# An attention and mixture-of-experts layer on one core: four program blocks made one, head outputs loaded earlier, the key-head loop written out

## The edit

The four functions are given one block and one set of eight PSUM banks, so an engine goes on into the next stage as soon as its own work and the semaphores allow. Buffers that stages hand over share places (`pair_raw`, `rows_raw`, `bands`, `left`, `right`). Attention's loads and splits wait for single events of `project`; its loop over the key heads becomes a Python loop of four. The last key head also brings the first two experts' weights and tokens in. `combine` gets four PSUM banks, and its head outputs are loaded at `t + 4` instead of `t + 2`. The sums of the routing scores move from between the shared expert's steps to before the rotation, and the shared expert's rows are stored from ScalarE's queue.

```diff
@@ build
-        project(nc, ins, d, keep)
...
-        attend(nc, ins, d, keep)
...
-        experts(nc, ins, d, keep)
-        combine(nc, ins, d, keep, out)
+        block = ctx.enter_context(nc.Block())
+        early = project(nc, ins, d, keep, block)
...
+        attention = attend(nc, ins, d, keep, block, early, parts, mlp)
+        experts(nc, ins, d, keep, block, early, attention, mlp, mix)
+        combine(nc, ins, d, keep, out, block, mlp, mix)
@@ project
+            for k in range(K):
+                link(v.tensor_tensor(rc, hot(k), score, ALU.mult))
+                link(v.tensor_reduce(wk[:, k, :], rc, AX.X, ALU.add))
+
             dve.wait_ge(pos_ready, 1)
...
-                if g < K // 2:
-                    for k in (2 * g, 2 * g + 1):
-                        link(v.tensor_tensor(rc, hot(k), score, ALU.mult))
-                        link(v.tensor_reduce(wk[:, k, :], rc, AX.X, ALU.add))
@@ attend
         def for_each_head(engine, do):
-            with engine.Fori(0, KV - 1) as j:
-                do(j, True)
-            do(KV - 1, False)
+        for j in range(KV):
+            do(j, j < KV - 1)
@@ attend, SyncE
+        sp.wait_ge(early["wv_ready"], 2)
+        for k in range(4):
+            sp.wait_ge(early["row_stored"][k], 16 * 4)
         with sp.Fori(0, KV) as j:
...
+        for e in range(2):
+            sp.dma_start(mlp["gu_raw"][:, e, :, :], ins["wgu"][e]).then_inc(mlp["gu_loaded"][e], 16)
+        sp.wait_ge(bank_filled, JU * KV - HU + UNITS[0])
+        for e in range(2):
+            sp.dma_start(mlp["dn_raw"][:, e, :, :], ins["wdn"][e]).then_inc(mlp["dn_loaded"][e], 16)
@@ attend, GpSimd
+        pool.wait_ge(early["turned"], 4 * ROPED)
+        pool.wait_ge(early["shared_ready"], NC + 1)
         with pool.Fori(0, KV) as j:
...
+        pool.wait_ge(scores_ready, JU * KV + SCORE_CREDIT)
+        for e in range(2):
+            pool.wait_ge(mlp["gu_loaded"][e], 16)
+            nc.gpsimd.tensor_tensor(whole(mlp["gu_hi"][e]), ...).then_inc(split_hi, 1)
+            pool.wait_ge(split_hi, 24 * KV + e + 1)
+            nc.gpsimd.tensor_tensor(mlp["gu_lo"][e], ...).then_inc(mlp["first_gu"], 1)
@@ attend, the order of the turns: the first tokens are transposed 8 units before the end
+            if not more and u == JU - OPENING:
+                yield ("experts",)
@@ attend, VectorE and TensorE, ahead of the key heads
+        dve.wait_ge(early["down_psum"], NT)
...
         head(0, True, begin=True)
+        pe.wait_ge(early["down_evicted"], NT)
         for_each_head(pe, head)
@@ experts, TensorE
-            tokens(0, 0)
-            gate_up(0, 0)
-            tokens(1, 1)
+        pe.wait_ge(mlp["first_gu"], 1)
+        gate_up(0, 0)
+        mlp["turn_tokens"](pe, 1, 1)
+        pe.wait_ge(*attention["out_ready"])
+        pe.wait_ge(mlp["first_gu"], 2)
@@ experts, ScalarE, the end
         gate(E - 1, 1)
+        mix["round_heads"](act, 0, 0)
         evict(E - 2, 0)
         store(E - 2, 0)
+        mix["round_heads"](act, 1, 1)
         evict(E - 1, 1)
@@ combine
+    BANKS = 4
+    p_s = keep["psum"][:, 2:2 + BANKS, :]
...
+                load_heads(t + 4, b)
+            load_shared(t + 2, b)
+            store(t, b)
+            load_x(t + 2, b)
@@ combine, VectorE
+            if ahead:
+                rest_of_heads(t + 2, q % 2)
+            blend(t, q % 2)
+            if ahead:
+                next_slots(t + 2, q % 2)
+            finish(t, q % 2, q)
```

More of the change, by code:

```diff
@@ L43 @@
 ROPED = HEADS + KV
+UNITS = [4 * (r + 1) for r in range(NG)]
+BEFORE = [sum(UNITS[:r]) for r in range(NG)]
+HU = sum(UNITS)
+PRING, NRING = 4, 8
 C_ID, C_MASK, C_UPPER, C_ONES, C_ITEM, C_BASE = 0, 128, 256, 384, 512, 544
@@ L121, in project @@
         sdn_hi, sdn_lo = w_hi, w_lo
[L122 to L126, removed]
+        held = sb("held", [P, K, NT])
+        p_t, p_p, p_v = (keep["psum"][:, a:b, :] for a, b in ((0, 2), (2, 6), (6, 8)))
         ident = cst[:, C_ID:C_ID + P]
@@ L649, in _, with attention_parts, attend @@
                     last.then_inc(down_psum, 1)
[L652 to L663, removed]
+    return {"turned": rot_ready, "row_stored": row_stored, "scattered": scattered, "xn_stored": xn_stored, "wv_ready": wv_ready,
+            "shared_ready": shared_ready, "down_psum": down_psum, "down_evicted": down_evicted}
+def attention_parts(nc, keep):
+    with ExitStack() as ctx:
+        sb = lambda n, s, dt=F32: ctx.enter_context(nc.sbuf_tensor(n, s, dt))
+        m = {"prob": sb("prob", [P, HU * TG])}
+        m |= {n: sb(n, [P, PRING, TG], F32R) for n in ("pt_hi", "pt_lo")}
+        m |= {n: sb(n, [P, 2, TG]) for n in ("inv_cols", "head_out")}
+        m |= {"mask": sb("mask", [P, TG]), "chunk_min": sb("chunk_min", [P, NRING, 4]), "row_min": sb("row_min", [P, NRING]),
+              "chunk_sum": sb("chunk_sum", [P, NG, 4, NG])}
+        m |= {n: sb(n, [P, NG, 4]) for n in ("row_sum", "inv_sum")}
+    return m
+def attend(nc, ins, d, keep, block, early, parts, mlp):
     JU = G * HU
-    SRING, TRING, PRING, NRING = 5, 2, 4, 8
+    SRING, TRING = 5, 2
     LAG = 2
@@ new lines, in attend, with rows @@
+    sum_chain, inv_ready, inv_stored = sem("sum_chain"), sem("inv_ready"), sem("inv_stored")
+    cols_loaded = [sem(f"cols_loaded{b}") for b in range(2)]
+    pv_done, out_ready = sem("pv_done"), sem("out_ready")
+    index_loaded = sem("index_loaded")
+    out_stored = [sem(f"out_stored{b}") for b in range(2)]
+    SCORE_CREDIT, PV_CREDIT = HU, 16
+    groups = [(g, r) for g in range(G) for r in range(NG)]
+    def rows(g, r):
+        return [(i, 16 * g + 4 * r + i, r + 1) for i in range(4)]
@@ new lines, in chunk_index, with first_key, width, prob_at @@
+    def chunk_index(g, r, i, c):
+        return HU * g + BEFORE[r] + i * (r + 1) + c
+    def first_key(r, i, c):
+        return TG * c - (TG // 2 if i == 0 and c == r > 0 else 0)
+    def width(r, i, c):
+        return (first_key(r, i, c + 1) if c < r else TG * r + P * (i + 1)) - first_key(r, i, c)
+    def prob_at(r, i, key):
+        return TG * (BEFORE[r] + i * (r + 1)) + key
+    def unit_index(g, r, k):
+        return HU * g + BEFORE[r] + k
+    def first_row(r, k):
+        return max(0, k - 4 * r)
@@ new lines, in attend, with turns @@
+    chunks = [(g, r, i, c) for g in range(G + 1) for r in range(NG) for i in range(4) for c in range(r + 1)]
+    opening = [("chunk", *c) for c in chunks[:AHEAD - HOLD]]
+    def turns(more):
+        made = AHEAD - HOLD
+        for u, (g, r, k) in enumerate((g, r, k) for g, r in groups for k in range(UNITS[r])):
+            if k == LAG - 1 and (g, r) != groups[0]:
+                yield "out", *groups[NG * g + r - 1], 0
+            yield "unit", g, r, k
+            if not more and u == JU - OPENING:
+                yield ("experts",)
+            want = u + 1 + AHEAD - HOLD + sum(u >= a for a in EXTRA)
+            want = min(want, JU) if u + 1 + AHEAD - HOLD < JU else u + 1 + AHEAD - HOLD
+            for c in chunks[made:want] if more or made < JU else []:
+                yield "chunk", *c
+            made = max(made, want)
+        yield "out", *groups[-1], 0
@@ new lines, in late_chunks, with for_each_head, _, load @@
+    def late_chunks():
+        return chunks[AHEAD - HOLD - EXP_LAG:AHEAD - HOLD]
+    def for_each_head(engine, do):
+        for j in range(KV):
+            do(j, j < KV - 1)
+    @block.sync
+    def _(sp):
+        def load(j, g, r):
+            if g == 0:
+                sp.wait_ge(k_split, 4 * j + r + 1)
+                sp.dma_start(k_raw[:, r:r + 1, :], d["qk"][bass.ds(HEADS + j, 1), :, r * TG:(r + 1) * TG]
+                             .rearrange("a p n -> p a n")).then_inc(k_loaded[r], 16)
+            sp.wait_ge(q_split, 16 * j + 4 * g + r + 1)
+            sp.dma_start(q_raw[:, r:r + 1, :], d["qk"][bass.ds(G * j + g, 1), :, r * TG:(r + 1) * TG]
+                         .rearrange("a p n -> p a n")).then_inc(q_loaded[r], 16)
+            if g == 0:
+                sp.wait_ge(v_split, 4 * j + r + 1)
+                sp.dma_start(v_raw[:, 4 * r:4 * r + 4, :],
+                             d["v"].rearrange("(n p) c -> p n c", p=P)[:, 4 * r:4 * r + 4, bass.ds(j * HD, HD)])\
+                  .then_inc(v_loaded[r], 16)
+        sp.wait_ge(early["wv_ready"], 2)
+        for k in range(4):
+            sp.wait_ge(early["row_stored"][k], 16 * 4)
+        with sp.Fori(0, KV) as j:
+            for r in range(NG):
+                load(j, 0, r)
+            for g, r in groups[NG:]:
+                load(j, g, r)
+        sp.wait_ge(early["scattered"], 16 * NT * K)
+        sp.dma_start(keep["index"].rearrange("p (e h) -> p e h", h=2), d["slot_token"].rearrange("(e p h) o -> p e (h o)", e=E, h=2)).then_inc(index_loaded, 16)
+        sp.wait_ge(q_split, 16 * KV + 4)
+        sp.wait_ge(k_split, 4 * KV + 4)
+        for e in range(2):
[3 more added lines that the diff above has]
```

(144 more changed lines are left out.)

1212 lines of the change are left out of this document (511 added, 701 removed).

## What the kernel has to compute

```python
def reference(x, ...):                       # x: 1 x 2048 x 512, float32
    xn = layernorm(x)
    q, k, v = xn @ Wq + bq, xn @ Wk + bk, xn @ Wv + bv   # 16, 4, 4 heads of 128
    q, k = rope(q), rope(k)
    wei = softmax(where(tril, q @ k.T / sqrt(16), -inf))
    s = (wei @ v) @ Wo + bo
    h = xn                                   # the experts: 32 of them, 6 per token, 192 slots each
    scores = sqrt(softplus(h @ gate_w.T))
    topk_idx = top_k(scores + bias, 6)
    topk_w = 1.5 * scores[topk_idx] / sum(scores[topk_idx])
    routed = sum over k of topk_w * (silu(xb @ w_gate.T) * (xb @ w_up.T)) @ w_down.T   # full slots drop tokens
    shared = clip(silu(h @ sg.T) * (h @ su.T), -10, 10) @ sd.T
    return x + s * silu(routed + shared)
```

## The kernel as it stood

| | before |
|---|---|
| median of 3 runs | 2006.75 us (2001.51 to 2007.65) |
| the profiled execution's own time | 2008.39 us |
| its span | 2006.6 us |
| TensorE busy, granted clock | 1873.4 us (93%), 0.979 |
| VectorE busy | 1465.4 us (73%) |
| ScalarE busy | 1147.0 us (57%) |
| GpSimd busy | 688.8 us (34%) |
| instructions | 35447 |

### One profiled run, no edit

One profiled execution on the slowest core, in us unless ns is written; L12 is line 12 of the kernel. 1 busy time (PEld: TensorE's weight loads), 2 busy tenths in 40 slices (PEclk: granted clock), 3 DMA queues, 4 the chain that ended last, 5 costly groups with the idle time before them and its releaser, 6 DMA issues. The chain is left out here.

```text
span 2006.6 us, 35447 instructions
## 1 busy us (share of the span) xinstructions
PE 1873.4 (93%) x10049; PEld 1559.5 (78%) x10050; DVE 1465.4 (73%) x2779; ACT 1147.0 (57%) x2415; POOL 688.8 (34%) x537
## 2 busy tenths in 40 slices
PE   6999999879999999999899999999997999978999
PEld 4688888658888778888788888788886988866777
DVE  7777776358878778788678787788775666656775
ACT  3255553247666666766566666666765776751221
POOL 1167611072210521212421105212104676638763
PEclk9999999989999999999999999999998999988999
DMA  6233332241221111311212211211215898957742
GB/s 243 86 126 120 116 120 74 80 114 38 75 66 47 54 44 49 83 51 39 59 38 74 64 47 50 53 48 33 85 43 188 300 304 293 313 203 260 264 157 94
DMA packets 139147, 230.53 MB, mean 115 GB/s; under 512 B 29937, under 2 KB 71025, under 8 KB 132472
## 3 DMA queue, kind: packets, MB, share of 16 engines
q1 hardware_dynamic: 63584, 141.41, 21.0%
q10 hardware_dynamic: 60568, 62.11, 10.2%
q0 software_dynamic: 14848, 25.26, 4.4%
HBM read 173.97 MB, written 67.31 MB: 120 GB/s over the span
## 5 line engine op out<-in xcount | busy, mean ns | idle before, releaser
L889 ACT ACTIVATE pt_hi<-p_tr 128x512 fp32r<-128x512 f32 (+3 forms) x640 | 342.4, 535 | 279.1 <-PE p_tr L1039 264.5
L971 DVE TENSOR_TENSOR pt_lo<-p_tr,pt_hi 128x512 fp32r<-128x512 f32 (+3 forms) x640 | 390.2, 610 | 122.0 <-ACT pt_hi L889 115.3
L875 ACT ACTIVATE prob<-p_s,row_min 128x512 f32<-128x512 f32 (+3 forms) x640 | 397.5, 621 | 85.7 <-DVE row_min L964 39.1
L1039 PE MATMUL p_tr<-cst,prob 128*128 128x128 f32 x2176 | 344.2, 273 | 7.2 <-issue 6.8
L1039 PEld LDWEIGHTS p_tr<-cst,prob 128*128 128x128 f32 x2176 | 271.0, 141 | 65.8 <-issue 7.9
L73 PE MATMUL p_o<-pt_hi,v_hi 128*128 128x512 f32 (+3 forms) x640 | 285.3, 446 | 35.8 <-DVE head_out L989 34.1
L803 POOL TENSOR_TENSOR q_hi<-pair_raw,cst 128x512 fp32r<-128x512 f32 x64 | 82.5, 1290 | 665.5 <-PE p_s L1018 591.4
L947 DVE TENSOR_REDUCE chunk_min<-p_s 128x1 f32<-128x512 f32 (+1 forms) x384 | 251.6, 656 | 36.3 <-PE p_s L1018 30.0
L1016 PE MATMUL p_s<-k_hi,q_hi 128*128 128x512 f32 (+3 forms) x640 | 240.6, 376 | 23.0 <-POOL k_lo L806 13.9
L75 PE MATMUL p_o<-pt_hi,v_lo 128*128 128x512 f32 (+3 forms) x640 | 235.3, 368 | 0.0
L1018 PE MATMUL p_s<-k_hi,q_lo 128*128 128x512 f32 (+3 forms) x640 | 234.4, 366 | 0.0
(11 more groups left out here) (205 smaller groups left out, 3828.6 us busy)
## 6 DMA issues: line engine op xcount, KB each, us to landing
pair_raw<-in_wgu SPq DMA_DIRECT2D x32, 1024.0 KB, 7.8
qk_heads<-t SPq DMA_DIRECT2D x80, 256.0 KB, 2.4
pair_raw<-qk_heads SPq DMA_DIRECT2D x80, 256.0 KB, 3.3
inv_cols<-inverse_sums ACTq DMA_DIRECT2D x64, 256.0 KB, 3.2
o_heads<-head_out ACTq DMA_DIRECT2D x64, 256.0 KB, 2.3
pair_raw<-o_heads SPq DMA_DIRECT2D x16, 1024.0 KB, 5.8
dn_raw<-in_wdn ACTq DMA_DIRECT2D x30, 512.0 KB, 6.1
expert_rows<-rows_out ACTq DMA_DIRECT2D x32, 384.0 KB, 4.0
```

Source lines behind the costliest of these rows:

```text
L875: nc.scalar.activation(prob[:, at:at + w], p_s[:, m % SRING, 0:w], ACT.Exp, bias=row_min[:, row % NRING:row % NRING + 1], scale=-1.0, accu ...
L889: nc.scalar.activation(pt_hi[:, m % PRING, x:TG], p_t[:, m % TRING, x:TG], ACT.Copy)\
L971: v.tensor_tensor(pt_lo[:, m % PRING, x:TG], p_t[:, m % TRING, x:TG], pt_hi[:, m % PRING, x:TG].bitcast(F32), ALU.subtract).then_inc(pt_re ...
L1039: last = nc.tensor.transpose(p_t[:, m % TRING, i * P:(i + 1) * P], prob[:, at:at + P], ident)
```

## Measured

New time over old: 0.9587, so faster.

The changed kernel takes 1922.14 us (median of 4 runs, 1918.8 to 1925.68) against 2005.42 us before: a ratio of 0.9587, with a 95% interval of 0.9562 to 0.9612, or 83 us less. 1940 us was predicted, in a range of 1918 to 1963 us. The profiled execution spans 1921.8 us against 2006.6 us; TensorE is busy 1853.5 us (96% of the span), and its mean granted clock rose from 0.979 to 0.996.

The account below looks back on a forecast made before the run. TensorE, busy 93% of the span, was taken as the bound, losing time at seams between stages and key heads. The terms 16 + 17 + 12 + 22 = 67 us gave 1940 us, range 1918 to 1963 us.

Parts of the forecast that it names:

- four terms: Gains at projections to attention, key heads, attention to experts, and experts to combine: 16 + 17 + 12 + 22 = 67 us.
- Projections to attention: TensorE's 13.9 us wait for the first split keys plus 5 us of half clock behind it; 16 of 19 us returned.
- Key heads: Attention's loop: two turns at about 7 us each and a milder third seam, 18 us; straight code should return 17.
- a milder third seam: The exit of attention's loop over key heads, counted with two turns of the loop as 18 us together.
- shows no such loss: The last key head already runs as straight code without slow fetching, so the slower case was given little.
- Attention to experts: 4.6 us for the sequencer, 10 us idle, 5 us of clock; about 12 returned, the first expert's chain staying exposed.
- Experts to output stage: 19.8 us in two waits for split head outputs and some 5 us of clock behind them; about 22 returned.
- Loads further ahead: At experts to combine: with four banks, they return about 22 us; the output stage itself stays bound by TensorE.
- The fall to the other side: Attention's four code copies stream in too slowly, each head grows by 20 us, about 2020 us; chance of slower 0.04.

## Afterwards

### Why the prediction was right, and which term of it was too small

The time fell from 2005.4 to 1922.1 us, by 4.1%; I had forecast 1940 us. Two causes make it up. The single program block lets each stage's first loads and splits run while TensorE still works on the stage before, so TensorE no longer stops, and no longer restarts at half clock, where stages meet: with the overlap taken away again by waits the kernel took 1975.5 us, about 49 us more. And the key-head loop written out saved most of the rest: with the loop put back alone the kernel took 1953.2 us, about 25 us more, and writing out the loop alone in the old kernel saved about 30 us. The two together make 74 to 79 of the 83 us. The measured time lay in the forecast range, but within 5 us of its lower end at 1918 us, because three of the four terms were too small.

**The bound was named rightly.** I said that TensorE bounds the kernel and loses only at seams. Its matmuls stayed the same, and its busy share rose from 93 to 96% of a shorter span. The mean granted clock went from 0.979 to 0.996; the stretches at half clock (1.2 of 2.4 GHz), most of which began in or behind its idle times, shrank from 85 to 15 us within the spans. The Trainium skill, TensorE: Matmul & The Clock Gate, Part 1, says that a gate passes half the clock's pulses when the engine has been idle and all of them once it is busy; the trace agrees: behind the wait of 13.9 us for the first split keys the clock was 0.52 for 10 us, so a long idle time is paid twice.

**Projections to attention: predicted 16 us, 20.7 us measured.** I held back 3 of 19 us for the first splits and needed not: the 13.9 us wait for the first split keys and the half clock behind it are gone. Of the 20.7 us, 2.5 come from before the seam: the shared expert's last matmul starts at 393.5 instead of 396.0 us.

**Key heads: predicted 17 us, 28.2 us measured. This is the step that failed.** The prediction said that two turns of the loop and a milder exit are 18 us, of which straight code should return 17. It priced only the ends of a turn. The wait at a jump was real: 3.4 us each before, 3.65 us with the loop put back, in "issue". The Trainium skill, Runtime: NRT & Kernel Launch, Instruction fetch mechanics, says that a taken branch to code outside the fetched window stalls until it is fetched, and that kernels therefore prefer to be written out; the trace agrees at the jump: in the 10 us around the first one the DMA queues that bring instructions moved 7 packets, where attention's whole part has 126 in 1083 us. By that rule alone the gain would have been my 17 us. But nearly every wait inside a looped turn compares with a value that the sequencer first computes in registers. With each of the first three heads in a loop of a single turn, so that nothing jumps but the counter stays in a register, the heads took 270.6, 271.5 and 274.0 us against 264.7, 265.3 and 265.4 us written out, and the kernel 1955.3 us: about 31 us more than written out, no less than the 25 us of the real loop. TensorE's waits for VectorE to empty the output bank between query groups were 37.3 us there and 20.4 us in the changed kernel. VectorE was busy about 80% of this part and took turns with ScalarE and TensorE for each group, so I take it that some tenths of a microsecond in a sequencer reach TensorE where the three meet; which of the three engines' registers matter most was not separated. So the term was mis-sized because it left out the whole turn: by the traces the two jumps cost 7.6 us, and the rest of the three looped heads 20.4 us. The medians do not separate the jump, since the run without one was no faster than the run with the real loop.

The sign was in the trace of the kernel before: the third turn left the loop with no wait in "issue" and still took 272.7 us, and TensorE waited 34.1 us for the output bank in all. I read the exit as "a milder third seam" and did not ask why it was one. That the fourth, straight head "shows no such loss" was used for the fear that long code streams in too slowly. That reading was right: none of the first three written-out heads took longer than 265.4 us.

**Attention to experts: predicted 12 us, 18.1 us measured.** I listed 4.6 us for the sequencer beside 10 us idle and 5 us of clock, but that wait lies inside the 10 us, so some 15 us were priced and 3 us left for the exposed chain of the first expert. Up to the first gate and up matmul 9.7 us were gained (11.1 us behind the last transpose before, 1.4 us after). The other 8.4 us came later, where I had not looked: from 1540 to 1550 us TensorE had been busy for 6.56 of 10 us at a clock of 0.80. What remained was one wait of 2.2 us on the split tokens and a clock of 0.83 in one 10 us stretch. With the first weights held back by waits, TensorE stood still for 17.8 us there.

**Experts to output stage: predicted 22 us, 17.8 us measured.** The two waits of 19.8 us in all went to none, and with the clock behind them the seam gave 24 us, though an eviction of the last expert rows now costs 2.1 us. I had said that the output stage itself stays bound by TensorE and gave its pace no term, and there the new kernel lost about 6 us: each tile's matmuls took 11.81 us against 11.53 (11.8 us in every run with the new stage whose loads kept up), and the end came 6.8 us behind the last matmul's start against 4.5, since the last tile's expert rows are blended later. Why the matmuls are longer stayed open. Without this loss the kernel would have come to about 1916 us by my estimate, below the forecast range, so that the range held is in part luck.

**Loads further ahead.** I named them as one cause of this last gain, and they are needed but not interchangeable: with the load two tiles ahead in the new order of the queues the kernel took 2022.3 us, since a load of 7.4 us then stood in a ring with each tile's result, and TensorE waited 67.1 us for split head outputs. I had expected no change from that run. What the earlier load is worth in the old order was not tried.

The fall to the other side did not happen: the trace shows no wait in "issue" between the written-out heads, and no loss to fetching.

### What to carry to other kernels

Price a hardware loop by its whole turn and not by its ends: compare a looped turn with a straight one of the same work, in pieces, and count the sequencers' register operations. Here it mattered where three busy engines hand small pieces to one another. Look for a stage's end where a block makes every engine wait, and sum the idle time and the half clock behind it. Before a load is moved to another place in a queue, follow the ring through all in-order queues that it closes.

### What the runs showed of the hardware that was not expected

In the traces with a looped counter a fused register operation takes a sequencer 37 ns at the median on TensorE and ScalarE and 46 ns on VectorE. Some 1500 more of them on each of VectorE and ScalarE and 1750 on TensorE, over three key heads, went with about 21 us in TensorE's time, though each alone is shorter than any instruction that VectorE itself runs (68 ns at the least). The Trainium skill, Perfetto Trace Analysis, Sequencer Loop, says that a sequencer executes control instructions itself and queues the others for the engine; the trace agrees, with sequencer time and "issue" between VectorE's instructions at the end of a query group, where the counter was in a register.

The same matmuls of 128x512 took 389 ns at the median in the old output stage and 394 to 396 ns in the new one, at full clock in both, and 11.81 us a tile against 11.53. No run here shows the reason.
